# Weight tiles dequantized two at a time, a second z2p buffer, and fewer drains on VectorE

## The chip, the cores and the metric

One Trainium2 chip, eight cores, all running the same program on another batch element each. The time is that of the slowest core in device microseconds, for one launch.

## What is computed

Each core has x of 2048 tokens x 1024. In short:

```python
xn = layernorm(x)                              # no scale, no shift
s  = linear_attention(xn, Wq, Wk, Wv, Wo)      # softplus features, 16 heads, causal
h  = layernorm(xn) * ln_gamma + ln_beta
w1 = (fc1_q - 128) * fc1_scales                # 1024 x 4096, one scale row per 128 rows
w2 = (fc2_q - 128) * fc2_scales                # 4096 x 1024, the same
z  = silu(h @ w1 + fc1_bias) @ w2 + fc2_bias
g  = silu(xn + 0.5 * z)
out = x + s * g
```

fc1_q and fc2_q are int32 numbers from 0 to 255. Every matmul with a 3-term split (high and low bf16 parts, L144 to L146) stands for one float32 product.

## The kernel before

The kernel is written with explicit semaphores; each engine works through its own program in order. There are three stages.

The first (A1) transposes Wq, Wk and Wv, then goes through 8 chunks of 256 tokens. For each chunk VectorE computes two blocks of statistics (`stats_block`, L430: the mean and the inverse variance of x, then of xn), asks ScalarE for a square root in between, polishes it, writes xn, and evacuates the transposes of xn (L478). TensorE waits for `a1_xnr` (L781), transposes, and does the projections. The second (A2) is linear attention, 8 chunks, and writes s to DRAM.

The third is the FFN, in two passes (`fi` = 0 and 1), each with half of the 4096 hidden columns, since the weights of one half, split in two bf16 parts, fill SBUF. A pass begins with the dequantization of 8 fc1 tiles (128 x 2048): GpSimd issues the load of int32 values (`F_DEQ`, two slots, L354), ScalarE's queue that of the scale row, copied to all partitions (`F_SREP`, two slots, L707), 1 MB each. VectorE (the loop that ends at L567) does (q - 128) * scale into a scratch tile, casts it to the high part, and subtracts for the low part, which raises `f_deq`. The loads wait for `f_deq`: tile t is loaded when t - 2 has been dequantized (L353, L705). Then come 8 chunks of 256 tokens. In chunk 0, between the evacuation of the transposes (L602) and the residuals (L620), VectorE dequantizes the 16 fc2 tiles (128 x 1024, 0.5 MB, in place in `F_IC2`, until L617) in the same manner. TensorE's matmuls of chunk 0 wait for all that. For each chunk VectorE computes both layer norms (four tensor_scalars, then the scale and the shift) and raises `f_lnr` and `f_xc` (L592, L593); TensorE transposes (L976), multiplies with w1, ScalarE applies silu (L728) and casts (L733), VectorE writes the low part (L620), and TensorE multiplies with w2.

In pass 0 ScalarE evacuates 0.5 * z to `F_ZP` (L743), and SyncE stores it to `z2p_sc` (L319). SyncE's program for pass 0, in order: wait for `f_xc` (the buffer of x is free), load x of chunk c (L299), wait for `f_zev` (L318, both halves evacuated), store z. VectorE waits in front of the layer norm of chunk c for the load of x (L569), for TensorE's transposes and, in pass 0, for the store of chunk c - 1 (L573). In pass 1 the stored z is loaded again and GpSimd finishes the output.

Operations of VectorE called through `vd` (class DrainAfter, L158 to L170) are each followed by a drain; their rows in the profile all bear the line L167. Those called through `vector` are not.

Of the kernel before, what the change touches and what calls it, by code (L numbers as in the profile page):

```python
# [11 lines left out]
ALU = mybir.AluOpType  # L12
AX = mybir.AxisListType.X
# [3 lines left out]
D = 1024  # L17
FF = 4096
C1 = 256
NC1 = T // C1  # L20
# [10 lines left out]
W1AH, W1AL = 0, 16384  # L31
W2AH, W2AL = 32768, 49152

A1_XB = [0, 2048]
A1_XN = 4096
# [10 lines left out]
A2_VA = [17408, 19488]  # L46
# [9 lines left out]
F_X = 0  # L56
F_XN = 2048
F_LN2 = 4096
# [5 lines left out]
F_ZP = 14336  # L64
F_OUT = 4096
F_DEQ = [8192, 10240]
F_SREP = [12288, 14336]
F_IC2 = [12288, 13312]
F_SR2 = [4096, 5120]

NUM_PS = 2048

# [15 lines left out]
def build_nc(debug=False, max_phase=4):  # L88
    MP = max_phase
# [28 lines left out]
    sem = lambda nm: es.enter_context(nc.semaphore(nm))  # L118

    with es:  # L120
        WA = sbuf("WA", [P, 32768])
# [3 lines left out]
        stats = sbuf("stats", [P, 72])  # L125
# [11 lines left out]
        def wb(off, n):  # L137
            return WB[:, off:off + n]
# [9 lines left out]
        def ar(off, n):  # L148
            return AR[:, off:off + n]
# [79 lines left out]
        a2_dkv = sem("a2_dkv")  # L229
        f_gs = sem("f_gs")  # L230
        f_st = [sem("f_st%d" % i) for i in range(2)]

        block = es.enter_context(nc.Block())

        @block.sync
        def _(sync):
# [57 lines left out]
            for fi in range(max(0, MP - 2)):  # L294
                sync.wait_ge(phb[1 + fi], PHB)
                for c in range(NC1):
                    if c >= 1:
                        sync.wait_ge(f_xc[fi], c)
                    sync.dma_start(  # L299
                        out=ar(F_X, 2048).rearrange("p (s d) -> p s d", s=2),  # L300
                        in_=x_in[c * C1:(c + 1) * C1, :]
                        .rearrange("(s p) d -> p s d", p=P)
                    ).then_inc(f_ldx[fi], 16)
                    if fi == 1:
                        if c == 0:
                            sync.wait_ge(f_deq[1], 24)
                        if c >= 1:
                            sync.wait_ge(f_st[1], 32 * c)
                        sync.dma_start(
                            out=ar(F_S, 2048).rearrange("p (s d) -> p s d", s=2),  # L310
                            in_=s_sc[2 * c:2 * c + 2].rearrange("s p d -> p s d")
                        ).then_inc(f_ldz, 16)
                        sync.dma_start(
                            out=ar(F_ZP, 2048).rearrange("p (s d) -> p s d", s=2),
                            in_=z2p_sc[c].rearrange("s p d -> p s d")
                        ).then_inc(f_ldz, 16)
                    if fi == 0:
                        sync.wait_ge(f_zev[0], 2 * c + 2)  # L318
                        inst = sync.dma_start(  # L319
                            out=z2p_sc[c].rearrange("s p d -> p s d"),  # L320
                            in_=ar(F_ZP, 2048).rearrange("p (s d) -> p s d", s=2))
                        inst.then_inc(f_st[0], 16)
                if fi == 0:
                    sync.wait_ge(f_st[0], 16 * NC1)
                    sync.nop().then_inc(phb[2], 1)
            sync.wait_ge(f_st[1], 32 * NC1 if MP >= 4 else 0)

# [68 lines left out]
        def _(vector):  # L396
# [16 lines left out]
            for c in range(NC1):  # L413
# [14 lines left out]
                tmp3d = tmp2d.rearrange("r (s d) -> r s d", d=1024)  # L428

                def stats_block(srcap2, srcap3, mo, ao):  # L430
                    vd.reduce_sum(mo, srcap3, axis=AX)
                    vd.tensor_scalar_mul(mo, mo, 1.0 / D)
                    vd.tensor_mul(tmp2d, srcap2, srcap2)
                    vd.reduce_sum(ao, tmp3d, axis=AX)
                    vd.tensor_scalar_mul(ao, ao, 1.0 / D)
                    vd.tensor_mul(tcols, mo, mo)
                    vd.tensor_sub(ao, ao, tcols)
                    vd.tensor_scalar_add(ao, ao, EPS_LN)
                    vd.reciprocal(iacols, ao)

# [11 lines left out]
                polish(rcols)  # L452
                for s_ in range(2):
                    sc_ = stats[:, (8 * c + 4 * s_):(8 * c + 4 * s_) + 4]
                    vd.tensor_scalar(ar(A1_XN + s_ * 1024, 1024),
                                     ar(xb + s_ * 1024, 1024),
                                     sc_[:, 0:1], sc_[:, 1:2],
                                     ALU.subtract, ALU.mult)
# [21 lines left out]
            vector.engine_nop().then_inc(phb[0], 1)  # L480
            vector.wait_ge(phb[0], PHB)
            if MP >= 2:
                vd.memset(kvsb[0][:], 0.0)
            for sl in range(2 if MP >= 2 else 0):
                for sub in range(2):
                    vd.memset(WA[:, A2_VA[sl] + sub * 1040:A2_VA[sl] + sub * 1040 + 1040]
                              .rearrange("r (h e) -> r h e", e=65)[:, :, 64:65], 1.0)
# [58 lines left out]
            for fi in range(max(0, MP - 2)):  # L546
                vector.wait_ge(phb[1 + fi], PHB)
                if fi == 0:
                    vd.tensor_scalar_mul(b2rep[:], b2rep[:], 0.5)
                for ti in range(8):  # L550
                    is1 = ti < 8
                    n = 2048 if is1 else 1024
                    slot = (ti % 2) if is1 else ((ti - 8) % 2)
                    vector.wait_ge(f_dld[fi][ti % 2], 16 * (ti // 2 + 1))
                    vector.wait_ge(f_dls[fi][ti % 2], 16 * (ti // 2 + 1))
                    if is1:
                        dh = wb(W1AH + ti * 2048, n)
                        dl = wb(W1AL + ti * 2048, n)
                    else:
                        dh = wb(W2AH + (ti - 8) * 1024, n)  # L560
                        dl = wb(W2AL + (ti - 8) * 1024, n)
                    tmp = ar(F_XN, n)
                    vd.scalar_tensor_tensor(
                        tmp, ar(F_DEQ[slot], n), -128.0, ar(F_SREP[slot], n),
                        ALU.add, ALU.mult)
                    vd.tensor_copy(dh, tmp)
                    vd.tensor_sub(dl, tmp, dh).then_inc(f_deq[fi], 1)  # L567
                for c in range(NC1):
                    vector.wait_ge(f_ldx[fi], 16 * (c + 1))  # L569
                    if c >= 1:  # L570
                        vector.wait_ge(f_tr[fi], 4 * c)
                        if fi == 0:
                            vector.wait_ge(f_st[0], 16 * c)  # L573
                        else:
                            vector.wait_ge(f_og0, c)
                    for s_ in range(2):
                        sc_ = stats[:, (2 * c + s_) * 4:(2 * c + s_) * 4 + 4]
                        xap = ar(F_X + s_ * 1024, 1024)
                        xnap = ar(F_XN + s_ * 1024, 1024)
                        vd.tensor_scalar(xnap, xap, sc_[:, 0:1], sc_[:, 1:2],  # L580
                                         ALU.subtract, ALU.mult)
                        vd.tensor_scalar(ar(F_LN2 + s_ * 1024, 1024), xnap,
                                         sc_[:, 2:3], sc_[:, 3:4],
                                         ALU.subtract, ALU.mult)
                    gb = ar(F_LN2, 2048).rearrange("r (s d) -> r s d", d=1024)
                    vd.tensor_tensor(gb, gb,
                                     grep[:].unsqueeze(1).broadcast_to([P, 2, D]),
# [14 lines left out]
                        vector.tensor_tensor(sel(F_LN2TL), psrc, sel(F_LN2TH),  # L602
                                             ALU.subtract).then_inc(f_tre[fi], 1)
                    if c == 0:
                        for ti in range(8, 24):
                            n = 1024
                            slot = (ti - 8) % 2
                            vector.wait_ge(f_dld[fi][ti % 2], 16 * (ti // 2 + 1))
                            vector.wait_ge(f_dls[fi][ti % 2], 16 * (ti // 2 + 1))
                            dh = wb(W2AH + (ti - 8) * 1024, n)  # L610
                            dl = wb(W2AL + (ti - 8) * 1024, n)
                            stg = ar(F_IC2[slot], n)
                            vd.scalar_tensor_tensor(
                                stg, stg, -128.0, ar(F_SR2[slot], n),
                                ALU.add, ALU.mult)
                            vd.tensor_copy(dh, stg)
                            vd.tensor_sub(dl, stg, dh).then_inc(f_deq[fi], 1)  # L617
# [11 lines left out]
        def _(scalar):  # L629
# [70 lines left out]
            for fi in range(max(0, MP - 2)):  # L700
# [19 lines left out]
                for c in range(NC1):  # L720
# [333 lines left out]
```

## Time and profile before

| | us |
|---|---|
| median of 3 runs | 3772.61 |
| fastest, slowest of 3 | 3770.36, 3916.53 |
| the profiled execution | 3769.96 |
| its span, slowest core | 3768.4 |
| span of the fastest core | 3749.0 |
| busy: TensorE matmuls | 2797.7 |
| busy: VectorE | 1021.9 |
| busy: ScalarE | 444.9 |
| busy: GpSimd | 216.5 |

The profile is one execution, read on the slowest core. Times inside it count from the start of the span. A row of the waits names an instruction, what released it, the total, how many times and the longest. In rows in order of time the number in square brackets is the idle time of the engine before the row and what ended it. "DVE" is VectorE, "PE" TensorE, "SPq" SyncE's queue. The FFN's first pass runs from about 1765 to 2790 us, its second from there to the end.

### The profile page before, as it was taken

Reading aid. Unit: us, or ns where it says so; the run is one execution under the profiler, and the core shown is the slowest. Engines: PE = TensorE matmul, PEld = TensorE weight load, DVE = VectorE, ACT = ScalarE, POOL = GpSimd, SP = SyncE. Lnnn points to the kernel's source line nnn. Section 1 sums busy time; section 2 is a strip of 40 time slices with the busy share of each in tenths; the row PEclk is TensorE's granted clock in tenths of the full one; section 3 lists DMA queues with packets and bytes.
Section 4 is the critical chain, followed back from the end, with each engine's and each line's share of the span. In section 5 each row is a group of like instructions: output and inputs, shape, how many; then the busy total and the mean of one; then the engine's idle time right before and its main releaser. Section 6 shows DMA issues by size and latency. Waiting matters only on the chain.

```text
span 3768.4 us, 41095 instructions; the slowest of 8 cores (3749.0 to 3768.4 us)
## 1 busy us (share of the span) xinstructions
PE 2797.7 (74%) x17088; PEld 1968.6 (52%) x17088; DVE 1021.9 (27%) x1422; ACT 444.9 (12%) x817; POOL 216.5 (6%) x136
## 2 busy tenths in 40 slices
PE   1588888874888898895147779877761588888887
PEld 1366665553666676673035556555530356556554
DVE  1822222213221112211731110211117422232221
ACT  0022222220000000000001111111110111111111
POOL 0000000000000000000000000000000122222122
PEclk9988888885766666666578889888885799999998
DMA  8311111115221022102630000000025311111111
GB/s 177 87 45 46 56 46 56 45 45 112 45 45 35 16 45 45 40 12 67 202 110 23 23 23 23 1 23 23 23 99 192 123 46 45 46 45 45 45 21 25
DMA packets 91687, 214.12 MB, mean 57 GB/s; under 512 B 37488, under 2 KB 54128, under 8 KB 85232
## 3 DMA queue, kind: packets, MB, share of 16 engines
q1 hardware_dynamic: 67888, 100.85, 9.2%
q0 software_dynamic: 12096, 60.30, 6.2%
q10 hardware_dynamic: 11520, 50.34, 4.7%
q8 instruction: 138, 2.26, 0.2%
q14 instruction: 45, 0.37, 0.0%
HBM read 161.14 MB, written 58.72 MB: 58 GB/s over the span
## 4 chain that ended last, share of the span: by engine, by line
PE 69%; DVE 14%; DMA 9%; issue 3%; DVEq 2%; another core or an unknown queue 2%; ACT 1%; POOLq 0%; SPq 0%; ACTq 0%; POOL 0%
PE PS L144 18%; PE PS L145 18%; PE PS L146 18%; DVE AR L167 7%; PE PS L932 3%; PE PS L883 3%; DMA AR<-fc1q 2%; DMA AR<-fc2q 2%; DVEq L168 2%; DVE WA L167 2%; PE PS L926 2%; PE PS L923 2%; DVE stats L167 2%; PE PS L888 1%
## 5 line engine op out<-in xcount | busy, mean ns | idle before, releaser
L144 PE MATMUL PS<-AR,WA 128*128 128x256 bf16 x3072 | 859.4, 280 | 45.2 <-DVE AR L602 30.4
L145 PE MATMUL PS<-AR,WA 128*128 128x256 bf16 x3072 | 859.1, 280 | 0.0
L146 PE MATMUL PS<-AR,WA 128*128 128x256 bf16 x3072 | 857.8, 279 | 0.0
L144 PE MATMUL PS<-WA,AR 128*128 128x512 bf16 x1536 | 595.9, 388 | 181.2 <-DVE AR L620 144.8
L145 PE MATMUL PS<-WA,AR 128*128 128x512 bf16 x1536 | 595.1, 387 | 0.0
L146 PE MATMUL PS<-WA,AR 128*128 128x512 bf16 x1536 | 592.8, 386 | 0.0
L620 DVE TENSOR_TENSOR AR<-YTMP,AR 128x256 bf16<-128x256 f32 x256 | 147.0, 575 | 1166.0 <-ACT AR L733 1165.7
L144 PEld LDWEIGHTS PS<-AR,WA 128*128 128x128 bf16 x3072 | 308.0, 100 | 120.5 <-issue 54.6
L145 PEld LDWEIGHTS PS<-AR,WA 128*128 128x128 bf16 x3072 | 307.8, 100 | 66.0 <-issue 0.3
L976 PE MATMUL PS<-ident_s,AR 128*128 128x128 f32 x256 | 65.8, 425 | 369.6 <-DVEq L592 351.2
L144 PEld LDWEIGHTS PS<-WA,AR 128*128 128x128 bf16 x1536 | 152.5, 99 | 349.7 <-issue 203.1
L146 PEld LDWEIGHTS PS<-AR,WA 128*128 128x128 bf16 x3072 | 308.4, 100 | 43.4
L728 ACT ACTIVATE YTMP<-PS,b_s 128x256 f32<-128x256 f32 x256 | 121.4, 474 | 1391.2 <-PE PS L146 1228.4
L146 PEld LDWEIGHTS PS<-WA,AR 128*128 128x128 bf16 x1536 | 153.1, 100 | 190.6 <-issue 16.2
L976 PEld LDWEIGHTS PS<-ident_s,AR 128*128 128x128 f32 x256 | 48.0, 220 | 389.0 <-issue 389.0
L145 PEld LDWEIGHTS PS<-WA,AR 128*128 128x128 bf16 x1536 | 152.4, 99 | 159.3 <-issue 11.6
L932 PE MATMUL PS<-AR,WA 64*128 64x65 f32 x448 | 135.5, 396 | 0.0
L883 PE MATMUL PS<-WA 64*128 64x256 f32 x256 | 132.3, 617 | 0.0
L791 PE MATMUL PS<-ident_s,AR 128*128 128x128 f32 x128 | 32.9, 425 | 132.1 <-DVE AR L478 78.8
L167 DVE TENSOR_TENSOR stats<-stats 128x2 f32<-128x2 f32 x80 | 12.9, 162 | 421.7 <-ACT stats L643 416.2
L774 PE MATMUL PS<-ident_s,WA 128*128 128x128 f32 x192 | 49.4, 426 | 96.8 <-DMA WA<-wq 75.4
L695 ACT COPY AR<-PS 128x512 f32<-128x512 f32 x16 | 9.4, 586 | 901.8 <-PE PS L146 901.8
(81 smaller groups left out, 2385.0 us busy)
## 6 DMA issues: line engine op xcount, KB each, us to landing
AR<-x_in SPq DMA_DIRECT2D x24, 1024.0 KB, 9.1
AR<-s ACTq DMA_DIRECT2D x16, 1024.0 KB, 6.9
AR<-fc1q POOLq DMA_DIRECT2D x16, 1024.0 KB, 9.2
AR<-fc2q POOLq DMA_DIRECT2D x32, 512.0 KB, 5.3
AR<-s ACTq DMA_DIRECT2D x32, 512.0 KB, 4.5
qf_sc<-AR SPq DMA_DIRECT2D x8, 1024.0 KB, 4.0
kf_sc<-AR SPq DMA_DIRECT2D x8, 1024.0 KB, 3.9
v_sc<-AR SPq DMA_DIRECT2D x8, 1024.0 KB, 5.9
```

The costliest lines, as they stand in the source:

```text
L144: tensor.matmul(out, lh, rh, start=start, stop=False)
L145: tensor.matmul(out, lh, rl, start=False, stop=False)
L146: return tensor.matmul(out, ll, rh, start=False, stop=stop)
L167: r = f(*a, **k)
L168: self._e.drain()
L620: vector.tensor_sub(arb(F_YL + ft * 256, 256), YTMP[:, (ft % 2) * 256:(ft % 2) * 256 + 256], arb(F_YH + ft * 256, 256)).then_inc(f_yev[fi], 1)
L728: scalar.activation(YTMP[:, (ft % 2) * 256:(ft % 2) * 256 + 256], bk(2 + ft % 2, 0, 256), AF.Silu, bias=b1_s[:, fi * 16 + ft:fi * 16 + ft ...
L883: tensor.matmul(bk(2 + h % 2, 0, 256), WA[0:64, kcol:kcol + 128], WA[0:64, qcol:qcol + 256], start=True, stop=True)
L923: last = tensor.matmul(reg, ar(A2_A + h * 384, 128), va_h(0), start=True, stop=(c == 0))
L926: tensor.matmul(reg, ar(A2_A + h * 384 + 128, 128), va_h(0), start=True, stop=False)
L932: last = tensor.matmul(reg, WA[0:64, qcol:qcol + 128], kvsb[c % 2][:, h * 65:h * 65 + 65], start=False, stop=True)
L976: inst = tensor.transpose(bk(g % 2, j * 128, 128), ar(F_LN2 + s_ * 1024, 1024)[:, dt * 128:dt * 128 + 128], ident_s[:])
```

## The change

The dequantization loops take two tiles at a time: VectorE waits for the data and scales of both, does the same operation for one and then the other with a drain only behind the two, works in place (no scratch tile for fc1 any more), and raises `f_deq` twice at the end, once per subtraction. The staging of z in pass 0 gets a second buffer (`F_ZPB`) and two semaphores (`f_zst`), so the waits for the store go to the chunk before the last. In the layer norm of the FFN and in the A1 stage operations that don't depend on each other are put side by side with one drain behind them; in `stats_block` a multiplication and a subtraction become one scalar_tensor_tensor. Five memsets at the start of A2 share one drain. The loads' own waits (GpSimd and ScalarE) and SyncE's order are not touched.

```diff
+F_ZPB = [14336, 12288]
@@ sync
                         sync.wait_ge(f_zev[0], 2 * c + 2)
                         inst = sync.dma_start(
                             out=z2p_sc[c].rearrange("s p d -> p s d"),
-                            in_=ar(F_ZP, 2048).rearrange("p (s d) -> p s d", s=2))
-                        inst.then_inc(f_st[0], 16)
+                            in_=ar(F_ZPB[c % 2], 2048).rearrange("p (s d) -> p s d", s=2))
+                        inst.then_inc(f_zst[c % 2], 16)
                 if fi == 0:
-                    sync.wait_ge(f_st[0], 16 * NC1)
+                    sync.wait_ge(f_zst[0], 16 * (NC1 // 2))
+                    sync.wait_ge(f_zst[1], 16 * (NC1 // 2))
@@ vector, stats_block
-                    vd.reduce_sum(mo, srcap3, axis=AX)
-                    vd.tensor_scalar_mul(mo, mo, 1.0 / D)
-                    vd.tensor_mul(tmp2d, srcap2, srcap2)
-                    vd.reduce_sum(ao, tmp3d, axis=AX)
-                    vd.tensor_scalar_mul(ao, ao, 1.0 / D)
+                    vector.reduce_sum(mo, srcap3, axis=AX)
+                    vector.tensor_mul(tmp2d, srcap2, srcap2)
+                    vector.drain()
+                    vector.reduce_sum(ao, tmp3d, axis=AX)
+                    vector.tensor_scalar_mul(mo, mo, 1.0 / D)
+                    vector.drain()
                     vd.tensor_mul(tcols, mo, mo)
-                    vd.tensor_sub(ao, ao, tcols)
+                    vd.scalar_tensor_tensor(ao, ao, 1.0 / D, tcols,
+                                            ALU.mult, ALU.subtract)
@@ vector, fc1 tiles
-                for ti in range(8):
...
-                    vd.scalar_tensor_tensor(
-                        tmp, ar(F_DEQ[slot], n), -128.0, ar(F_SREP[slot], n),
-                        ALU.add, ALU.mult)
-                    vd.tensor_copy(dh, tmp)
-                    vd.tensor_sub(dl, tmp, dh).then_inc(f_deq[fi], 1)
+                for pr in range(4):
+                    t0, t1 = 2 * pr, 2 * pr + 1
+                    for sl_ in range(2):
+                        vector.wait_ge(f_dld[fi][sl_], 16 * (pr + 1))
+                        vector.wait_ge(f_dls[fi][sl_], 16 * (pr + 1))
+                    sA, sB = ar(F_DEQ[0], 2048), ar(F_DEQ[1], 2048)
+                    vector.scalar_tensor_tensor(
+                        sA, sA, -128.0, ar(F_SREP[0], 2048), ALU.add, ALU.mult)
+                    vector.scalar_tensor_tensor(
+                        sB, sB, -128.0, ar(F_SREP[1], 2048), ALU.add, ALU.mult)
+                    vector.drain()
+                    hA, hB = wb(W1AH + t0 * 2048, 2048), wb(W1AH + t1 * 2048, 2048)
+                    vector.tensor_copy(hA, sA)
+                    vector.tensor_copy(hB, sB)
+                    vector.drain()
+                    vector.tensor_sub(wb(W1AL + t0 * 2048, 2048), sA, hA
+                                      ).then_inc(f_deq[fi], 1)
+                    vector.tensor_sub(wb(W1AL + t1 * 2048, 2048), sB, hB
+                                      ).then_inc(f_deq[fi], 1)
+                    vector.drain()
@@ vector, in front of the layer norm
                         if fi == 0:
-                            vector.wait_ge(f_st[0], 16 * c)
+                            if c >= 2:
+                                vector.wait_ge(f_zst[c % 2], 16 * (c // 2))
@@ vector, the layer norm: per s_ two vd.tensor_scalar before
+                    for s_ in range(2):
+                        vector.tensor_scalar(
+                            ar(F_XN + s_ * 1024, 1024), ar(F_X + s_ * 1024, 1024),
...
+                    vector.drain()
+                    for s_ in range(2):
+                        vector.tensor_scalar(
+                            ar(F_LN2 + s_ * 1024, 1024), ar(F_XN + s_ * 1024, 1024),
...
+                    vector.drain()
@@ vector, fc2 tiles: in pairs as above, waits 16 * (5 + pr), in chunk 0
...
@@ scalar
-                            if s_ == 0 and c >= 1:
-                                scalar.wait_ge(f_st[0], 16 * c)
+                            if s_ == 0 and c >= 2:
+                                scalar.wait_ge(f_zst[c % 2], 16 * (c // 2))
                             scalar.activation(
-                                ar(F_ZP + s_ * 1024, 1024),
+                                ar(F_ZPB[c % 2] + s_ * 1024, 1024),
```

## Rows read from the trace of the kernel before

**Rows 1.** The waits: engine, line, releaser: total us, times, longest us.
```profile
PE PS L976 <- DVEq L592: 351.2, 16, 89.5
PE PS L144 <- DVE AR L620: 144.8, 8, 70.5
```

**Rows 2.** Order of time, fc1 tiles, both passes: start us, us, engine, line, operation.
```profile
1766.10 1.08 POOL L354 DMA_DIRECT2D AR<-fc1q  x2 [3.06 <-SPq L293]
1782.32 2.29 DVE L167 SCALAR_TENSOR_TENSOR AR<-AR 128x2048 f32<-128x2048 f32 x1 [15.99 <-DMA AR<-fc1q]
1784.69 1.23 DVE L167 CAST WA<-AR 128x2048 bf16<-128x2048 f32 x1
1785.99 2.29 DVE L167 TENSOR_TENSOR WA<-AR,WA 128x2048 bf16<-128x2048 f32 x1
...
1788.82 0.53 POOL L354 DMA_DIRECT2D AR<-fc1q  x1 [21.65 <-DVE WA L167]
...
1839.40 2.29 DVE L167 TENSOR_TENSOR WA<-AR,WA 128x2048 bf16<-128x2048 f32 x1
...
2809.88 2.29 DVE L167 SCALAR_TENSOR_TENSOR AR<-AR 128x2048 f32<-128x2048 f32 x1 [24.32 <-DMA AR<-fc1q]
...
2866.95 2.29 DVE L167 TENSOR_TENSOR WA<-AR,WA 128x2048 bf16<-128x2048 f32 x1
```

**Rows 3.** Order of time, fc2 tiles of pass 0, then two landings.
```profile
1855.64 0.82 ACTq L716 DMA_DIRECT2D AR<-s  x2
1859.96 1.22 DVE L167 SCALAR_TENSOR_TENSOR AR<-AR 128x1024 f32<-128x1024 f32 x1 [2.49 <-DMA AR<-s]
...
1869.56 1.23 DVE L167 SCALAR_TENSOR_TENSOR AR<-AR 128x1024 f32<-128x1024 f32 x1 [2.79 <-DMA AR<-fc2q]
1870.86 0.69 DVE L167 CAST WA<-AR 128x1024 bf16<-128x1024 f32 x1
...
1873.39 0.53 POOL L362 DMA_DIRECT2D AR<-fc2q  x1 [5.55 <-DVE WA L167]
1876.91 0.53 POOL L362 DMA_DIRECT2D AR<-fc2q  x1 [2.99 <-DVE WA L167]
...
1932.61 1.23 DVE L167 TENSOR_TENSOR WA<-AR,WA 128x1024 bf16<-128x1024 f32 x1
...
AR<-s ACTq DMA_DIRECT2D x1, 512.0 KB, 5.1
AR<-fc2q POOLq DMA_DIRECT2D x1, 512.0 KB, 5.9
```

**Rows 4.** Order of time, boundary of chunks 0 and 1, pass 0; a landing.
```profile
2016.58 0.36 SPq L319 DMA_DIRECT2D z2p_sc<-AR  x1
2017.04 0.41 SPq L299 DMA_DIRECT2D AR<-x_in  x1
2024.21 3.48 DVE L167 TENSOR_SCALAR AR<-AR,stats 128x1024 f32<-128x1024 f32 x4 [12.39 <-DMA AR<-x_in]
2032.89 1.94 PE L976 MATMUL PS<-ident_s,AR 128*128 128x128 f32 x8 [17.51 <-DVEq L592]
...
z2p_sc<-AR SPq DMA_DIRECT2D x1, 1024.0 KB, 4.8
```

**Rows 5.** Order of time, two VectorE operations with no drain between them.
```profile
1852.27 0.69 DVE L602 TENSOR_TENSOR AR<-PS,AR 128x512 bf16<-128x512 f32 x1
1852.88 0.68 DVE L167 CAST AR<-PS 128x512 bf16<-128x512 f32 x1
```

**Rows 6.** DMA issues at 1766.1 and at 1788.8: count, KB, median us to landing.
```profile
AR<-fc1q POOLq DMA_DIRECT2D x2, 1024.0 KB, 17.6
AR<-fc1q POOLq DMA_DIRECT2D x1, 1024.0 KB, 8.4
```

**Rows 7.** Order of time, second statistics block of an A1 chunk.
```profile
250.06 0.17 DVE L167 TENSOR_SCALAR stats<-stats 128x2 f32<-128x2 f32 x1
...
259.34 1.09 PE L791 MATMUL PS<-ident_s,AR 128*128 128x128 f32 x4 [9.46 <-DVE AR L478]
```

More of the change, by code:

```diff
@@ L231, in build_nc @@
         f_st = [sem("f_st%d" % i) for i in range(2)]
+        f_zst = [sem("f_zst%d" % i) for i in range(2)]
         block = es.enter_context(nc.Block())
@@ L454, in _ @@
                     sc_ = stats[:, (8 * c + 4 * s_):(8 * c + 4 * s_) + 4]
[L455 to L458, printed above, removed]
+                    vector.tensor_scalar(ar(A1_XN + s_ * 1024, 1024),
+                                         ar(xb + s_ * 1024, 1024),
+                                         sc_[:, 0:1], sc_[:, 1:2],
+                                         ALU.subtract, ALU.mult)
+                vector.drain()
                 inst = vector.engine_nop()
@@ L482, in _ @@
             if MP >= 2:
-                vd.memset(kvsb[0][:], 0.0)
+                vector.memset(kvsb[0][:], 0.0)
             for sl in range(2 if MP >= 2 else 0):
                 for sub in range(2):
-                    vd.memset(WA[:, A2_VA[sl] + sub * 1040:A2_VA[sl] + sub * 1040 + 1040]
-                              .rearrange("r (h e) -> r h e", e=65)[:, :, 64:65], 1.0)
+                    vector.memset(
+                        WA[:, A2_VA[sl] + sub * 1040:A2_VA[sl] + sub * 1040 + 1040]
+                        .rearrange("r (h e) -> r h e", e=65)[:, :, 64:65], 1.0)
+            if MP >= 2:
+                vector.drain()
             for et8 in range(8 if MP >= 2 else 0):
@@ L549, in _ @@
                     vd.tensor_scalar_mul(b2rep[:], b2rep[:], 0.5)
-                for ti in range(8):
[L551 to L562, printed above, removed]
-                    vd.scalar_tensor_tensor(
-                        tmp, ar(F_DEQ[slot], n), -128.0, ar(F_SREP[slot], n),
-                        ALU.add, ALU.mult)
-                    vd.tensor_copy(dh, tmp)
-                    vd.tensor_sub(dl, tmp, dh).then_inc(f_deq[fi], 1)
+                for pr in range(4):
[18 more added lines that the diff above has]
+                    vector.drain()
                 for c in range(NC1):
@@ L572, in _ @@
                         if fi == 0:
-                            vector.wait_ge(f_st[0], 16 * c)
+                            if c >= 2:
+                                vector.wait_ge(f_zst[c % 2], 16 * (c // 2))
                         else:
                             vector.wait_ge(f_og0, c)
+                    scs = [stats[:, (2 * c + s_) * 4:(2 * c + s_) * 4 + 4]
+                           for s_ in range(2)]
                     for s_ in range(2):
[L577 to L584, printed above, removed]
+                        vector.tensor_scalar(
+                            ar(F_XN + s_ * 1024, 1024), ar(F_X + s_ * 1024, 1024),
+                            scs[s_][:, 0:1], scs[s_][:, 1:2],
+                            ALU.subtract, ALU.mult)
+                    vector.drain()
+                    for s_ in range(2):
+                        vector.tensor_scalar(
+                            ar(F_LN2 + s_ * 1024, 1024), ar(F_XN + s_ * 1024, 1024),
+                            scs[s_][:, 2:3], scs[s_][:, 3:4],
+                            ALU.subtract, ALU.mult)
+                    vector.drain()
                     gb = ar(F_LN2, 2048).rearrange("r (s d) -> r s d", d=1024)
@@ L604, in _ @@
                     if c == 0:
[L605 to L614, printed above, removed]
-                                ALU.add, ALU.mult)
-                            vd.tensor_copy(dh, stg)
-                            vd.tensor_sub(dl, stg, dh).then_inc(f_deq[fi], 1)
+                        for pr in range(8):
+                            i0, i1 = 2 * pr, 2 * pr + 1
+                            for sl_ in range(2):
+                                vector.wait_ge(f_dld[fi][sl_], 16 * (5 + pr))
+                                vector.wait_ge(f_dls[fi][sl_], 16 * (5 + pr))
+                            sA, sB = ar(F_IC2[0], 1024), ar(F_IC2[1], 1024)
+                            vector.scalar_tensor_tensor(
+                                sA, sA, -128.0, ar(F_SR2[0], 1024),
+                                ALU.add, ALU.mult)
+                            vector.scalar_tensor_tensor(
+                                sB, sB, -128.0, ar(F_SR2[1], 1024),
+                                ALU.add, ALU.mult)
+                            vector.drain()
+                            hA = wb(W2AH + i0 * 1024, 1024)
+                            hB = wb(W2AH + i1 * 1024, 1024)
+                            vector.tensor_copy(hA, sA)
+                            vector.tensor_copy(hB, sB)
+                            vector.drain()
+                            vector.tensor_sub(wb(W2AL + i0 * 1024, 1024), sA, hA
+                                              ).then_inc(f_deq[fi], 1)
+                            vector.tensor_sub(wb(W2AL + i1 * 1024, 1024), sB, hB
+                                              ).then_inc(f_deq[fi], 1)
+                            vector.drain()
                     for ft in range(16):
```

## The prediction, made before the changed kernel was run

> **What bounds the kernel now.** I read the waits first, to see where TensorE stands still, then the order of time around the longest of those stands, then the lone transfers inside them. TensorE is the engine that sets the end through most of the span, so what matters is where it waits. [rows 1] show two such places: it waits 351 us in all, 16 times, for the layer norm of a chunk (the release at L592), and 145 us, 8 times, for VectorE's L620. The longest of the first kind is 89.5 us and the longest of the second 70.5 us. Both belong to the start of an FFN pass. Before the first chunk VectorE dequantizes the eight fc1 tiles [rows 2], inside the first chunk it dequantizes the sixteen fc2 tiles [rows 3], and since it works in order, the residuals of L620 that TensorE needs stand behind them. So in these two stretches of each pass VectorE and its loads set the time, one for one. The other 14 waits for L592 are chunk boundaries: 7 of about 17.5 us in the first pass [rows 4], and the rest, (351.2 - 2 x 89.5 - 7 x 17.5) / 7, about 7 us each in the second.
>
> **Paired fc1 tiles.** Before, tile 0 starts at 1782.32 and tile 7 ends at 1839.40 + 2.29 = 1841.7 [rows 2]; the second pass takes the same time (2809.88 to 2866.95 + 2.29, 59.4 us both times). Per tile VectorE works 2.29 + 1.23 + 2.29 us with gaps of 0.07 us where it drains, 6.0 us in all. With two slots, the load for one slot runs while VectorE works on the other: the slot of tile 0 is free at 1785.99 + 2.29 = 1788.3 and its load is issued at 1788.82, while VectorE goes on with tile 1 [rows 2]. The change takes this cover away. Both slots are waited for before any work, and each is freed by its subtraction, which now stands last. So nothing is left to compute while a pair loads.
>
> VectorE's time for a pair: rows without a drain between them are 0.61 us apart for operations of 0.69 [rows 5], so an undrained neighbour starts 0.08 us before the end and a drained one 0.07 us behind it, and an undrained join saves 0.15 us. That gives 2.21 + 2.36 + 1.15 + 1.30 + 2.21 + 2.29 = 11.5, with the closing drain 11.6 us, against 12.0 for two tiles before: 0.45 us saved by the three joins.
>
> Then the load. Slot 0 is freed 2.3 us before the pair ends; one lone fc1q tile of 1 MB, which comes with 1 MB of scales, landed 8.4 us after its issue [rows 6]. Now 4 MB come together. The only rows like it are the first pair: issued at 1766.10, tile 0 landed by 1782.3, and the mean of the two is 17.6 us [rows 2, 6], so tile 1 landed 19.1 us after its own issue, at 1785.7; that burst also carried 1 MB of x. Four fifths of the 19.6 us from the first issue to the last landing is 15.7, the upper bound; the lower is 10.7 us (each tile as fast as a lone one, 2.3 + 8.4). I take 14.0 us from slot 0's issue to the later landing, nearer to the burst, which is the same thing but for the x, yet below it, because the 8 cores all began that burst together behind another transfer, and later pairs drift apart. VectorE is then idle 0.3 + 14.0 - 2.3 = 12.0 us at each of the three joins of pairs. The stage ends at 1785.9 + 4 x 11.6 + 3 x 12.0 = 1868.3 instead of 1841.7: 26.6 us later, of which 3.4 are the first pair waiting for tile 1. Bounds 16.7 and 31.7. In two passes +53 us (33 to 63).
>
> **Paired fc2 tiles.** The same with half the size. Before, 1859.96 to 1932.61 + 1.23 = 1933.8, that is 73.9 us for 16 tiles, 9.2 us for two [rows 3]. A pair now takes 1.15 + 1.30 + 0.61 + 0.76 + 1.23 = 5.05 us to the end of its first subtraction and 6.2 us to the second. The next loads are issued 0.3 and 1.5 us behind the first of these. A lone tile lands in 5.9 us [rows 3], where its neighbour was issued 3.5 us apart (1873.39, 1876.91) and both were down by 9.4 us after the first issue. Issued 1.2 us apart they land no earlier than 7.1 and no later than 9.4 us after it; I take 8.0, nearer to the first, since data that overlap still share the same transfer engines. The cycle is 5.05 + 0.3 + 8.0 = 13.35 us. The first pair can start when the second scale row is down, 1856.1 + 5.1 = 1861.1 (with 1855.64 the first of the two issues) [rows 3]. End: 1861.1 + 7 x 13.35 + 6.2 = 1960.8 against 1933.8: +27.0 us, bounds +20.7 and +36.8. In two passes +54 us (41 to 74). Nothing on TensorE covers it: it waits 70.5 us there already [rows 1], for the L620 that stands behind these tiles.
>
> The Trainium skill (Trainium Kernel Development and Optimization, Best Practices) says to double-buffer so that transfers and compute overlap; it speaks against this part, where the buffers stay two but are used as one, and the trace agrees, since of the 5.9 us of an fc2 load only 2.79 us show as idle time of VectorE before 1869.56 [rows 3].
>
> **The second z2p buffer.** It removes the wait of VectorE at L573 for the store of the chunk before. The store is issued at 2016.58 and takes 4.8 us, so is down at 2021.4 [rows 4]. The load of x for the next chunk is issued behind it, at 2017.04, by SyncE, which works in order and stands at L318 until ScalarE has evacuated the chunk. VectorE starts at 2024.21, released by that load. The load is not moved, so VectorE still starts there: 0 us. ScalarE's own wait at L742 was for a store that had landed a chunk ago: 0. At the end of the first pass SyncE still waits for all stores: 0.
>
> **Layer norm, statistics, memsets.** In a chunk's layer norm four tensor_scalars become two undrained pairs: 2 x 0.15 = 0.3 us. It is on the path in each of the 16 chunks, since TensorE waits for L592 every time [rows 1]: -4.8 us. In the first stage the second statistics block stands in front of the evacuations for which TensorE waits 9.46 us [rows 7]. One small operation goes (0.17 + 0.07 = 0.24 us from start to start), and two joins lose their drain (0.3): 0.54 us, in 8 second blocks and in the first block of chunk 0, where nothing else runs; the other first blocks lie under matmuls. -4.9 us. The two tensor_scalars that write xn save 0.15 us x 8 = -1.2 us. The memsets lie ahead of a wait for the wo load: 0. Together -10.8 us (a drain worth nothing would leave -2.2).
>
> The Trainium skill (VectorE: DVE Perf Modes, The DRAIN you can't avoid) states that chaining operations without a semaphore between them does not skip the flush of the pipe, so only the number of operations would count. The 0.61 us between undrained starts against 0.76 between drained ones [rows 5] say otherwise here. By the page the whole would be some 19 us slower than my sum.
>
> **Sum.** 53 + 54 - 11 = +96 us. The profiled execution took 3770.0 us (span 3768.4), 2.6 us under the median shown; against it, 3770 + 96 = 3866 us, 2.6% slower.
>
> **The rivals.**
> One, on the other side: the second z2p buffer lets the layer norm run under the previous chunk's matmuls. VectorE was done with the chunk before at 2024.21 - 12.39 = 2011.8 and needs 2032.89 - 2024.21 = 8.7 us until TensorE starts, so TensorE would start at 2020.5 instead of 2032.9: 12.4 us x 7 = 87 us gained, and the total is +9 us, 3779 us, not slower. It decides if the x load is issued before ScalarE's evacuation. Against it stands SyncE's order [rows 4]. 3 in 100; with cheap pairs as well it would be faster, 2 in 100.
> Two: loads in pairs cost no more than lone ones, each landing in 8.4 and 5.9 us. Then +33 + 41 - 11 = +63 us, 3833 us. For it: before, the transfer engines are not full all the time in these stretches. Against it: the first pair's 19.1 us. 18 in 100.
> Three: loads in pairs are as slow as the first burst and the 9.4 us of two fc2 tiles: +63 + 74 - 11 = +126 us, 3896 us. 12 in 100.
> Four: removing drains gives nothing. The joins inside the pairs (24 pairs x 0.45 = 10.8 us) and the 8.6 us elsewhere are lost: 3866 + 19 = 3885 us. 7 in 100; [rows 5] speak against it. The Trainium skill's page on VectorE says so.
>
> **How the numbers follow.** My forecast has 58 in 100 and is the likeliest, 3866 us. A measurement of this kernel tells about 2% (75 us) from no change, so slower begins at 3845. Below lie rival one and most of rival two, and a lower tail of the forecast: 23 in 100 within 2%, 2 in 100 faster, 75 in 100 slower. The range goes from 3828 to 3896: it takes in rivals two and four and reaches to rival three, and leaves out rival one, what lies under rival two and what lies over rival three, about 2 in 10. The forecast's own range is 3845 to 3885.
>
> **What the profile would show.** VectorE's rows in the fc1 stage: two operations of a kind together, then an idle of about 12 us released by fc1q three times a pass; fc1q landing in 12 to 14 us instead of 8.4. In fc2: 7 idles of about 7 us. TensorE's longest wait for L592 about 115 us, for L620 about 97 us. The 7 boundaries of the first pass still 17 us, released through the x load. If those shrink to some 4 us, rival one holds; if idle before the fc1 pairs is under 9 us, rival two; if undrained neighbours are 0.76 us apart, rival four. What would make the number wrong above all is the time of 4 MB and 2 MB bursts, which the rows bound but do not show.

## The result, and the profile after

The changed kernel takes 3870.6 us at the median against 3773.0 us, a ratio of 1.027 with a 95% interval of 1.0255 to 1.0284: some 102 us slower. The ratio compares executions of the usual, undisturbed state alone, while the medians take in a few slower ones, and so it gives 102 us and not the 98 us between the medians. The forecast was 3866 us. The profiled execution took 3873.0 us, its span 3871.5 us on the slowest core.

The waits of the changed kernel (engine, line, releaser: total us, times, longest us) answer to [rows 1]. L1003 is the transpose line that was L976, L609 the release that was L592, L647 the residual that was L620.

```profile
PE PS L1003 <- DVEq L609: 391.2, 16, 115.9
PE PS L145 <- DVE AR L647: 218.7, 6, 113.6
DVE AR L628 <- DMA AR<-fc2q: 122.1, 14, 10.2
DVE AR L565 <- DMA AR<-fc1q: 112.2, 8, 25.8
DVE AR L591 <- DMA AR<-x_in: 87.4, 7, 12.6
```

TensorE stands 391 us for the layer norm instead of 351 and 219 us for the residuals instead of 145. Both longest stands grew, from 89.5 to 115.9 and from 70.5 to 113.6 us. In the kernel before, VectorE's waits for the two kinds of weights were:

```profile
DVE AR L167 <- DMA AR<-fc1q: 62.2, 11, 24.3
DVE AR L167 <- DMA AR<-fc2q: 40.5, 26, 3.0
```

They are now 112 and 122 us. Of the fc1q waits, the first tile of each pass makes 40 us before and 45 us after. Behind the first tile that leaves 22 us before and 67 us after.

The order of time of VectorE and GpSimd's queue for the first two fc1 pairs of the first pass answers to [rows 2]:

```profile
1760.65 1.07 POOL L357 DMA_DIRECT2D AR<-fc1q  x2 [3.27 <-SPq L295]
...
1780.13 2.29 DVE L565 SCALAR_TENSOR_TENSOR AR<-AR 128x2048 f32<-128x2048 f32 x1 [19.25 <-DMA AR<-fc1q]
1782.34 2.28 DVE L567 SCALAR_TENSOR_TENSOR AR<-AR 128x2048 f32<-128x2048 f32 x1
1784.69 1.23 DVE L571 CAST WA<-AR 128x2048 bf16<-128x2048 f32 x1
...
1789.34 2.28 DVE L576 TENSOR_TENSOR WA<-AR,WA 128x2048 bf16<-128x2048 f32 x1
...
1789.96 0.53 POOL L357 DMA_DIRECT2D AR<-fc1q  x1 [28.24 <-DVE WA L574]
1792.16 0.53 POOL L357 DMA_DIRECT2D AR<-fc1q  x1 [1.67 <-DVE WA L576]
...
1804.73 2.29 DVE L565 SCALAR_TENSOR_TENSOR AR<-AR 128x2048 f32<-128x2048 f32 x1 [13.11 <-DMA AR<-fc1q]
```

A pair is worked on from 1780.13 to 1791.6, 11.5 us. The next loads are issued at its very end, 1789.96 and 1792.16, and VectorE idles 13.1 us until both are down, 14.8 us after the first issue. The other joins of two pairs idle 11.7 and 11.8 us in this pass and about 10.2 us, three times, in the second.

The fc2 pairs, order of time again, answer to [rows 3]:

```profile
1885.57 1.23 DVE L640 TENSOR_TENSOR WA<-AR,WA 128x1024 bf16<-128x1024 f32 x1
...
1887.33 0.53 POOL L365 DMA_DIRECT2D AR<-fc2q  x1 [23.52 <-DVE WA L640]
1888.47 0.53 POOL L365 DMA_DIRECT2D AR<-fc2q  x1 [0.61 <-DVE WA L642]
...
1896.32 1.23 DVE L628 SCALAR_TENSOR_TENSOR AR<-AR 128x1024 f32<-128x1024 f32 x1 [8.40 <-DMA AR<-fc2q]
```

The loads wait for the subtractions, and 9.0 us pass from the first issue to the start of the next pair.

The first boundary of chunks in the first pass answers to [rows 4]:

```profile
2069.23 0.36 SPq L321 DMA_DIRECT2D z2p_sc<-AR  x1
2069.69 0.41 SPq L301 DMA_DIRECT2D AR<-x_in  x1
...
2076.81 1.54 DVE L591 TENSOR_SCALAR AR<-AR,stats 128x1024 f32<-128x1024 f32 x2 [12.33 <-DMA AR<-x_in]
...
2085.15 1.94 PE L1003 MATMUL PS<-ident_s,AR 128*128 128x128 f32 x8 [17.12 <-DVEq L609]
```

With two z2p buffers VectorE idles 12.33 us instead of 12.39, released by the same load of x. Only the layer norm itself is 0.3 us shorter, and TensorE's wait went from 17.51 to 17.12 us.

### The profile page after: what moved, and what is told of

It is laid out like the page before. It is cut to its first block, busy times and chain, and to the rows that moved or that the text cites. A ratio compares the mean times of both kernels' runs of the same rounds, so it can differ in the third digit from the quotient of the medians.

```text
span 3871.5 us, 40914 instructions; the slowest of 8 cores (3855.1 to 3871.5 us)
## 1 busy us (share of the span) xinstructions
PE 2797.6 (72%) x17088; PEld 1970.5 (51%) x17088; DVE 999.2 (26%) x1406; ACT 444.8 (11%) x817; POOL 214.3 (6%) x136
## 4 chain that ended last, share of the span: by engine, by line
PE 67%; DVE 12%; DMA 10%; DVEq 5%; issue 2%; another core or an unknown queue 2%; ACT 1%; POOLq 0%; SPq 0%; ACTq 0%; POOL 0%
PE PS L145 17%; PE PS L146 17%; PE PS L147 17%; DVE AR L168 4%; PE PS L959 3%; DMA AR<-fc2q 3%; PE PS L910 3%; DMA AR<-fc1q 3%; PE PS L953 2%; PE PS L950 2%; DVEq L169 1%; PE PS L915 1%; DMA AR<-x_in 1%; DMA WA<-wo 1%
## 5 line engine op out<-in xcount | busy, mean ns | idle before, releaser
L146 PE MATMUL PS<-AR,WA 128*128 128x256 bf16 x3072 | 859.2, 280 | 0.0
L146 PE MATMUL PS<-WA,AR 128*128 128x512 bf16 x1536 | 593.9, 387 | 0.0
L647 DVE TENSOR_TENSOR AR<-YTMP,AR 128x256 bf16<-128x256 f32 x256 | 140.3, 549 | 1167.2 <-ACT AR L760 1166.9
L1003 PE MATMUL PS<-ident_s,AR 128*128 128x128 f32 x256 | 65.8, 426 | 409.4 <-DVEq L609 391.2
L146 PEld LDWEIGHTS PS<-AR,WA 128*128 128x128 bf16 x3072 | 307.9, 100 | 65.7
L1003 PEld LDWEIGHTS PS<-ident_s,AR 128*128 128x128 f32 x256 | 48.0, 220 | 428.7 <-issue 428.7
L146 PEld LDWEIGHTS PS<-WA,AR 128*128 128x128 bf16 x1536 | 152.5, 99 | 159.2 <-issue 11.2
L818 PE MATMUL PS<-ident_s,AR 128*128 128x128 f32 x128 | 32.9, 426 | 125.0 <-DVE AR L484 73.8
```

Source lines behind the costliest of these rows:

```text
L146: tensor.matmul(out, lh, rl, start=False, stop=False)
L647: vector.tensor_sub(arb(F_YL + ft * 256, 256), YTMP[:, (ft % 2) * 256:(ft % 2) * 256 + 256], arb(F_YH + ft * 256, 256)).then_inc(f_yev[fi], 1)
L1003: inst = tensor.transpose(bk(g % 2, j * 128, 128), ar(F_LN2 + s_ * 1024, 1024)[:, dt * 128:dt * 128 + 128], ident_s[:])
```

## The experiments

Every ratio is to the kernel before, and a gain or loss in us is the ratio's distance from 1 times its 3771 us. In brackets stands the 95% interval. Each trace is read on the slowest core of its own run, and where a text says "over the eight cores" it is the mean of all.

**Both kinds of pairs undone.** The changed kernel with the old loops for both kinds; the part for fc1 is shown, in extract.

```diff
-                for pr in range(4):
...
+                for ti in range(8):
...
+                    vd.scalar_tensor_tensor(
+                        tmp, ar(F_DEQ[slot], n), -128.0, ar(F_SREP[slot], n),
+                        ALU.add, ALU.mult)
+                    vd.tensor_copy(dh, tmp)
+                    vd.tensor_sub(dl, tmp, dh).then_inc(f_deq[fi], 1)
```

> The changed kernel with both dequantization loops put back to one tile at a time; the second z2p buffer and the fewer drains stay. My theory (the pairs leave nothing to compute while a pair loads, and cost 107 us): the whole loss goes and only the -10.8 us of the other edits is left, 3770 - 11 = about 3760 us, ratio 0.997 to the kernel before; VectorE idles 15 to 16 us before the first fc1 tile and 0 to 4 us before the later ones. Rival (the loss comes from elsewhere, such as the second z2p buffer or a changed order in the layer norm): it stays over 3830 us. Rival on drains (removing one gives nothing): 3768 us, ratio 0.9994.

Measured: ratio 0.9962 (0.9950 to 0.9975), -14 us. The loss is gone whole, and the rest of the change is a small gain. The order of time of VectorE in the first pass, fc1 tiles 0, 2, 3 and 4:

```profile
1781.69 2.29 DVE L168 SCALAR_TENSOR_TENSOR AR<-AR 128x2048 f32<-128x2048 f32 x1 [14.71 <-DMA AR<-fc1q]
...
1797.19 2.29 DVE L168 SCALAR_TENSOR_TENSOR AR<-AR 128x2048 f32<-128x2048 f32 x1 [3.36 <-DMA AR<-fc1q]
1804.31 2.29 DVE L168 SCALAR_TENSOR_TENSOR AR<-AR 128x2048 f32<-128x2048 f32 x1 [1.15 <-DMA AR<-fc1q]
1811.37 2.29 DVE L168 SCALAR_TENSOR_TENSOR AR<-AR 128x2048 f32<-128x2048 f32 x1 [1.11 <-DMA AR<-fc1q]
```

The first of these waits is for the first tile of the pass; behind it the same loads now show as 1 to 3 us of idle time. The interval's upper end, -9 us, also shuts out drains worth nothing (-2 us).

**One kind of pairs alone, in the kernel before.** The edit is the part of the change for fc1, or for fc2, as the diff ahead of the prediction shows it.

> The kernel before with only the fc1 tiles in pairs. My theory: 6 joins of 12.0 us plus the first pairs waiting for their second tile, +53 us, 3823 us, ratio 1.014. Rival (loads in pairs are as fast as lone ones): +33 us, 3803 us. Rival (nearly all of the loss is in fc2): under +20 us.

> The kernel before with only the fc2 tiles in pairs. My theory, with the idle of 8.0 us that the changed kernel shows in place of the 7 that I forecast: 14 joins, +54 to +62 us, 3824 to 3832 us, ratio 1.014 to 1.016. Rival (loads in pairs are as fast as lone ones): +41 us, 3811 us. The two one-sided kernels should add up to the loss of both, since they lie in different stretches.

Measured: fc1 1.0148 (1.0125 to 1.0172), +56 us; fc2 1.0168 (1.0150 to 1.0187), +63 us. Each kind costs what the forecast said or somewhat more; the two, 119 us, with the -14 us of the rest make 105, against 102 measured for the whole. With only fc2 in pairs the two waits split as they should:

```profile
PE PS L986 <- DVEq L592: 360.3, 16, 92.1
PE PS L144 <- DVE AR L630: 212.8, 5, 107.6
```

The stand for the layer norm is near that of [rows 1], and the stand for the residual carries nearly the whole loss: over the eight cores 345 and 147 us before, 352 and 205 us in this kernel. With only fc1 in pairs it is the other way, 397 and 146 us.

**The second z2p buffer alone.**

> The kernel before with only the second z2p buffer and its semaphores. My theory (the load of x lands after the store and is issued behind it, so the removed wait was never the last): 0 us, ratio 1.000 within 0.001; VectorE still idles 12.4 us at the boundaries of the first pass, until the load of x. Rival (the buffer lets the layer norm start earlier): 7 boundaries of up to 12.4 us, -87 us, ratio 0.977.

Measured: 0.9997 (0.9987 to 1.0007). The first boundary of chunks in the first pass:

```profile
2018.14 3.48 DVE L168 TENSOR_SCALAR AR<-AR,stats 128x1024 f32<-128x1024 f32 x4 [12.52 <-DMA AR<-x_in]
```

**What the buffer lacked.** In both of the next kernels SyncE issues the load of x for chunk c + 1 of the first pass before it waits for the evacuation of chunk c.

```diff
-                    if c >= 1:
-                        sync.wait_ge(f_xc[fi], c)
-                    sync.dma_start(
...
+                    for cx in ([0, 1] if c == 0 and fi == 0 else
+                               [c + 1] if fi == 0 else [c]):
+                        if cx >= NC1:
+                            continue
+                        if cx >= 1:
+                            sync.wait_ge(f_xc[fi], cx)
+                        sync.dma_start(
```

> The kernel before with the second z2p buffer, and with the load of x for the next chunk of the first pass issued as soon as its buffer is free, ahead of SyncE's wait for the evacuation. My theory (the x load in SyncE's order is what made the buffer worthless): VectorE starts the layer norm right behind its last residual, TensorE's wait for it at 7 boundaries falls from 17.5 to about 5 us, -87 us, 3685 us, ratio 0.977. Rival (something else, such as the store or a wait of TensorE, holds the boundary): under 30 us gained.

> The kernel before with the early load of x alone, one z2p buffer. My theory: VectorE then waits for the store of the chunk before, down at 2021.1 to 2021.4 in the first boundary instead of 2024.2 for the load, so 7 x 3 = 21 us are gained, ratio 0.994, and the wait before the layer norm is released by the store. Rival (the buffer is worth nothing even with the early load): the same time as with both edits.

Measured: with the second buffer 0.9768 (0.9750 to 0.9786), -87 us; without it 0.9916 (0.9887 to 0.9945), -32 us. The order of time at the first boundary, VectorE and then TensorE, first with both edits, then VectorE with the early load alone:

```profile
2013.22 0.43 DVE L628 TENSOR_TENSOR AR<-YTMP,AR 128x256 bf16<-128x256 f32 x1 [4.51 <-ACT AR L741]
2013.57 3.48 DVE L168 TENSOR_SCALAR AR<-AR,stats 128x1024 f32<-128x1024 f32 x4
...
2022.24 1.94 PE L984 MATMUL PS<-ident_s,AR 128*128 128x128 f32 x8 [5.03 <-DVEq L600]
```

```profile
2005.70 0.43 DVE L624 TENSOR_TENSOR AR<-YTMP,AR 128x256 bf16<-128x256 f32 x1 [4.51 <-ACT AR L737]
2014.94 3.49 DVE L167 TENSOR_SCALAR AR<-AR,stats 128x1024 f32<-128x1024 f32 x4 [8.82 <-DMA z2p_sc<-AR]
```

With both, no idle time stands before the layer norm, and TensorE waits 5.03 us for it where it waited 17.51 [rows 4]. With the early load alone VectorE waits 8.82 us for the store that the second buffer was made for. So the buffer is worth nothing alone, the load is worth 32 us alone, and the buffer is worth 55 more once the load is early: of two waits that end at almost the same time, removing the earlier one shows only when the later is gone. The load alone gained 32 us (21 to 43), where 21 us were expected. On every core VectorE's idle time at a boundary fell from about 12.5 to 8.8 us, 26 us in the seven. Part of what goes beyond the expectation is the store itself, which landed in 4.0 us at the median instead of 4.8: 0.8 us at each of seven boundaries, some 6 us. The rest lies within the interval.

**Pairs kept, slots freed early.** The changed kernel, with fc1's first operations writing to two scratch tiles.

```diff
-                    sA, sB = ar(F_DEQ[0], 2048), ar(F_DEQ[1], 2048)
+                    sA, sB = ar(F_XN, 2048), ar(F_LN2, 2048)
                     vector.scalar_tensor_tensor(
-                        sA, sA, -128.0, ar(F_SREP[0], 2048), ALU.add, ALU.mult)
+                        sA, ar(F_DEQ[0], 2048), -128.0, ar(F_SREP[0], 2048),
+                        ALU.add, ALU.mult).then_inc(f_deq[fi], 1)
...
-                    vector.tensor_sub(wb(W1AL + t0 * 2048, 2048), sA, hA
-                                      ).then_inc(f_deq[fi], 1)
+                    vector.tensor_sub(wb(W1AL + t0 * 2048, 2048), sA, hA)
```

> The changed kernel, fc1 tiles still in pairs with the same operations, but the first operation of each writes to another place, so that the slots are free behind it and not behind the last subtraction. My theory (the order in which slots are freed costs the time, not the pairing of the operations): the loads are issued about 7 us earlier in a pair, VectorE's idle at the 6 joins falls from 12 to about 5 us, -42 us against the changed kernel, about 3829 us, ratio to the kernel before 1.016. Rival (the idle is the price of waiting for both tiles, wherever they are freed): no more than 10 us gained.

Measured: 1.0164 (1.0145 to 1.0183) to the kernel before, where the changed kernel has 1.027: 40 us gained. The starts of pairs 1 to 3 of the first pass:

```profile
1799.82 2.29 DVE L565 SCALAR_TENSOR_TENSOR AR<-AR 128x2048 f32<-128x2048 f32 x1 [7.36 <-DMA AR<-fc1q]
1817.80 2.29 DVE L565 SCALAR_TENSOR_TENSOR AR<-AR 128x2048 f32<-128x2048 f32 x1 [6.45 <-DMA AR<-fc1q]
1834.99 2.29 DVE L565 SCALAR_TENSOR_TENSOR AR<-AR 128x2048 f32<-128x2048 f32 x1 [5.67 <-DMA AR<-fc1q]
```

The operations are paired as before and still wait for both tiles, yet the idle time is about half: over the eight cores a join idles 4.9 us on average, against 11.6 us in the changed kernel, and six times the difference is the 40 us. Most of the cost is that the slots come free at the end of the work. It is not the whole: 4.9 us are left for a pair, where two single tiles behind the first idled some 2.8 us together in the kernel before.

**Half the bytes.** The changed kernel, each scale row from the third tile of each kind on cut to 64 columns; the remaining columns are multiplied by stale values, so this kernel leaves out part of the dequantization.

```diff
-                            out=ar(F_SREP[ti % 2], 2048),
-                            in_=s1[ti:ti + 1, fi * 2048:(fi + 1) * 2048]
+                            out=ar(F_SREP[ti % 2], 2048 if ti < 2 else 64),
+                            in_=s1[ti:ti + 1, fi * 2048:fi * 2048 + (2048 if ti < 2 else 64)]
```

> The changed kernel, but each scale row from the third tile of each kind on is loaded for its first 64 columns only; the others keep old values, so the output is not the reference's. This leaves out nearly half of the bytes of each burst and no instruction. My theory (the joins wait for bytes): fc1q lands in about 9 instead of 12 to 15 us, the idle at an fc1 join falls from 12 to about 6 to 7 us, at an fc2 join from 8 to about 5, -65 to -75 us against the changed kernel, near 3800 us. Rival (the idle is a fixed delay of issue and landing): under 15 us gained.

One execution of it took 3864.6 us, not the expected 3800. Its idle times, on core 0, were 9.1, 9.3 and 8.9 us at the fc1 joins of the first pass and 80.8 us at the 14 fc2 joins. That was more idle time than the 6 to 7 and 5 us that I had expected, and the expectation was wrong. I had scaled the burst and forgotten my own lower bound: the second tile is issued 2.2 us behind the first and needs its lone landing, however few bytes travel with it. The same kernel was then timed with that as the theory.

> The changed kernel with the scale rows shortened to 64 columns from the third tile of each kind on, so that the output is not the reference's, timed this time. The first look showed idle of 9.1 us at the fc1 joins and 5.8 at the fc2 joins, which is what a lone load of the second tile needs (2.3 + 8.4 us from the first issue). Theory now (with half the bytes a join falls to the lone landing of its second tile and no further): 6 x 3 + 14 x 2.3 = 50 us under the changed kernel, ratio to the kernel before 1.013. Rival (the idle goes with the bytes): -70 us or more, ratio 1.008 or less. Rival (it does not depend on bytes): ratio 1.025.

Measured: 1.0143 (1.0092 to 1.0193), 48 us under the changed kernel. The interval holds 1.013 and keeps out 1.025 and 1.008. VectorE at two fc1 joins and two fc2 joins:

```profile
1801.36 2.29 DVE L565 SCALAR_TENSOR_TENSOR AR<-AR 128x2048 f32<-128x2048 f32 x1 [8.69 <-DMA AR<-fc1q]
1821.85 2.29 DVE L565 SCALAR_TENSOR_TENSOR AR<-AR 128x2048 f32<-128x2048 f32 x1 [8.99 <-DMA AR<-fc1q]
...
1884.08 1.23 DVE L628 SCALAR_TENSOR_TENSOR AR<-AR 128x1024 f32<-128x1024 f32 x1 [5.68 <-DMA AR<-fc2q]
1895.94 1.23 DVE L628 SCALAR_TENSOR_TENSOR AR<-AR 128x1024 f32<-128x1024 f32 x1 [5.70 <-DMA AR<-fc2q]
```

Over the eight cores the fc1 joins idle 8.5 us instead of 11.6 and the fc2 joins 5.8 instead of 8.0; over 6 and 14 joins that is 49 us, the measured gain. So about a quarter of either kind of join went with the bytes of the scale rows. What is left of an fc1 join is about what one tile alone needs: 0.5 us from the last subtraction to the issue and 8.4 us to the landing [rows 6]. How much of it the int32 values of the neighbouring tile still cost was not measured, since both tiles kept theirs. Whether the small scale loads themselves, 128 short pieces, slow the stream a little can't be told from this run.

**What the runs point to.** Single tiles with slots freed behind the first operation, in both loops, the early load of x, the second buffer and the fewer drains. For fc1 the scratch tile of the kernel before serves again; for fc2 a free one is used (here against the loop of the kernel before):

```diff
-                            stg = ar(F_IC2[slot], n)
-                            vd.scalar_tensor_tensor(
-                                stg, stg, -128.0, ar(F_SR2[slot], n),
-                                ALU.add, ALU.mult)
+                            stg = ar(F_DEQ[1] + slot * 1024, n)
+                            vector.scalar_tensor_tensor(
+                                stg, ar(F_IC2[slot], n), -128.0, ar(F_SR2[slot], n),
+                                ALU.add, ALU.mult).then_inc(f_deq[fi], 1)
+                            vector.drain()
```

> What the runs so far point to, put together: one tile at a time, as before, but with the slot of a tile free behind its first operation (for both fc1 and fc2, which writes to a scratch tile), the early load of x, the second z2p buffer and the fewer drains. Terms: the other edits of the change -13 us (as the unpaired kernel showed), the early load with the second buffer -87 us, and of the 12 us (fc1) and some 23 us (fc2) that VectorE idles for loads behind the first tile in each pass about 10 and 12 us go: -45 us. Together 3771 - 145 = about 3626 us, ratio 0.962. Rival (the transfers already run at their limit while tiles come one at a time, so freeing slots early gains nothing): 3671 us, ratio 0.973.

Measured: 3632.4 us at the median, ratio 0.9618 (0.9585 to 0.9650): 144 us faster than the kernel before. The expected 3626 us was 6 us off, and the interval shuts out the rival's 0.973. The parts of the 144 us were not measured one by one in this kernel. Its waits:

```profile
PE PS L997 <- DVEq L612: 240.0, 16, 81.3
PE PS L145 <- DVE AR L641: 120.1, 6, 59.7
DVE AR L576 <- DMA AR<-fc1q: 43.6, 6, 23.6
DVE AR L633 <- DMA AR<-fc2q: 17.7, 20, 2.3
```

The longest stands of TensorE are 8 and 11 us shorter than in [rows 1], and nearly all that is left of the wait for fc1q is the first tile of each pass (39.5 of 43.6 us, 23.6 us the longer one). That first wait, before any work of a pass can start, is the next thing to look at; it was not tried.

## Why the prediction was right, step by step

**What bounds the kernel.** Right. The loss is one for one in the two stretches before and inside chunk 0 of each pass: undoing the pairs takes all of it away, and the waits of TensorE for L609 and L647 grow by 40 and 74 us on the slowest core, by 50 and 59 us over the eight (on two cores the second stands at L146). The second z2p buffer moved nothing by itself; the memsets were not tried alone.

**fc1 pairs, +53 us (33 to 63).** Measured +56 us alone. The idle time at a join was forecast at 12.0 us; the six of the slowest core are 13.1, 11.7, 11.8 and three of 10.2, a mean of 11.2, and over the eight cores it is 11.6. That it came so near is in part luck. The 0.3 us from the subtraction to the issue were too little (see below), and the 14.0 us from slot 0's issue to the later landing too much: over the cores it is 11.6 - 0.5 + 2.2 = 13.3 us. The work of a pair was forecast at 11.5 us up to the last subtraction and is 11.5. The first burst landed 19.5 us after its issue (1760.65 to 1780.13), against 19.6 taken from [rows 2, 6].

**fc2 pairs, +54 us (41 to 74).** Measured +63 us alone; the mechanism is right, the term was too small. Two steps of it were mis-sized. From the end of the first subtraction to the issue I took 0.3 us. It is 0.53 us in the changed kernel (1885.57 + 1.23 to 1887.33), and [rows 2] had shown 0.54 (1785.99 + 2.29 to 1788.82): I misread a row that stood there. Over the 20 joins of both kinds that is 5 us. And from the first issue to the second landing I took 8.0 us, nearer to the lower end. On the slowest core it is 9.0 us at the first join, 8.0 to 9.4 in the first pass and more in the second; over the eight cores it is 8.0 - 0.5 + 1.1 = 8.6 us. The idle of all 14 joins is 122.1 us on the slowest core, 8.7 each, and 103.4 us, 7.4 each, on core 0; over the eight cores it is 111 us, 8.0 each, where the forecast was about 7.15, 100 us. The 11 us between answer to the 9 us by which the term was short, inside the bounds of 41 to 74 us. TensorE's longest stand for the residuals was forecast at 97 us. It is 113.6 us on the slowest core, in the second pass, where the seven joins idled 66 us instead of 50, and 98 to 109 us on the other seven.

**The z2p buffer, 0 us.** Measured 0.9997. The reason held as well: once the load of x was early, the gain came to 87 us (81 to 94), the number worked out for the first rival from [rows 4]. The rival was wrong of this change for the reason given, SyncE's order.

**Drains, -10.8 us.** Measured -14 us (-19 to -9) for these edits with the buffer. TensorE's two waits in the first stage fell from 78.8 and 53.3 us to 73.8 and 51.2, -7.1 against a forecast of -6.1, and all eight cores agree within 0.4 us. The one boundary shown fell by 0.39 against 0.3. Two undrained operations start 2.21 us apart (1780.13, 1782.34) where drained ones of that length start 2.35 apart (1782.34, 1784.69), much as [rows 5] had it for short ones. The fourth rival falls by it, and by the interval of the unpaired kernel. The Trainium skill (VectorE: DVE Perf Modes, The DRAIN you can't avoid) states that leaving out the semaphores between operations saves nothing. Of an explicit drain the trace says otherwise, by 0.14 us for each, and the measurement decides; no run here leaves out semaphores alone.

**The sum.** 56 + 63 - 14 = 105 us against 102 measured and 96 forecast. The forecast's own range, 3845 to 3885, held. The miss of 6 us is the fc2 term, 9 us short, and the fc1 term, 3 us short, against drains that gave 3 us more and 3 us by which the parts exceed the whole; the bounds given for the terms held. Only the 9 us are clear of the noise, since the interval of the fc2 kernel is 57 to 70 us. Rival two (pairs cost no more than lone loads, +63 us) and rival three (as slow as the first burst, +126 us) are both missed by 102 us, which lies between them. Rival two's condition describes the larger part of a join: it would leave 8.7 us at an fc1 join of the 11.6 measured.

## What to carry to other kernels

Two buffers hide a transfer only if each comes free while the other is still being worked on. Before an edit reorders work, write down when each slot is released, not how many slots there are: here the saved drains were worth 0.45 us a pair of fc1 tiles, and the idle time for a pair went from some 3 to over 11 us. And before a wait is removed, look at which of the waits at that place ends last, and what stands ahead of that transfer in its queue.

## What the runs showed that I had not expected

Halving the bytes of a burst took only 3 of some 12 us off an fc1 join. A load of 1 MB that also converts int32 to float landed at a median of 7.7 us in that kernel, with the load of its neighbour and short rows beside it, and 8.4 us with 1 MB of scales [rows 6]. So the bytes of the scales account for little of it.

The landing of a 1 MB store fell from 4.8 to 4.0 us when no load of 1 MB was issued half a microsecond behind it. It is 4.8 or 4.9 us on every core of the kernels with that order and 4.0 to 4.3 us in those with the early load, so a change in the order of one queue also made a transfer in it faster.

The slowest core's fc2 joins idled 7.5 to 8.8 us in the first pass and 8.0 to 10.2 us in the second, while its fc1 joins went the other way, 11.7 to 13.1 and then 10.2. It is not a rule of the passes: on core 0 the fc2 joins idled 7.0 to 7.9 and 7.0 to 8.0 us, the fc1 joins 11.6 to 12.6 and 11.6 to 13.6. What makes the cores and passes differ was not tried.
